# Attention scores in 32-row tiles of the array, with the row maxima added by an opening matmul

### What is the reference?

```python
# layer A, on xn = layernorm(x)
q, k, v = (xn @ Wq), (xn @ Wk), (xn @ Wv)            # (8, 256, 16 heads, 8)
attn = softmax(einsum('nqhd,nkhd->nqkh', q, k) / sqrt(8), over keys)
x = x + xn + einsum('nqkh,nkhd->nqhd', attn, v).reshape(8, 256, 128) @ Wout
# layer B, on xn = layernorm(x)
q, k, v = xn @ Wq + bq, xn @ Wk + bk, xn @ Wv + bv
q, k = rotary(q), rotary(k)
ao = softmax(q k^T / sqrt(8)) v
x1 = layernorm(xn + ao @ Wo + bo) * g1 + be1
comb = renormalised top 2 of softmax(x1 @ Wg + bg)   # 8 experts
y = gelu(x1 @ W1[e] + b1[e]) @ W2[e] + b2[e]         # 128 -> 512 -> 128
x = x + layernorm(x1 + sum_e comb[e] * y[e]) * g2 + be2
```

### What does the change do?

The two stacks, of queries and of keys with zero rows, become one stack without zeros: head j of a group has the 24 rows of its three products at partitions 32 j. The scores of a head, both times, use 24 contraction rows in the array's row tile at 32 j. The row maxima are no longer rows of the stack. They stand in a tile of their own, and a matmul with 16 contraction rows and 512 columns, whose weights are a selector of ones, opens the bank in which the two score matmuls then accumulate. The order of heads in main becomes the natural one, and the columns of Wv and the rows of Wout and Wo are permuted on the host for it. Maxima are transposed by two full transposes in place of four 32-column matmuls, and copied out by one instruction in place of four. The parts are written to DRAM by four transfers and read by twelve with runs of 4 KB, in place of one and fifteen. The expert stage has its own tiles for the split hidden values. The memsets and the rows of ones of the old key stack are gone.

```diff
-        qstack = [sb(f"qstack{i}", [P, GROUPS, SEQ], F32R) for i in range(3)]
-        kstack = [sb(f"kstack{i}", [P, HEADS, SEQ], F32R) for i in range(3)]
+        stack = [sb(f"stack{i}", [P, 2, GROUPS, SEQ], F32R) for i in range(3)]
+        hidden_hi, hidden_lo = sb("hidden_hi", [P, 8, TB], F32R), sb("hidden_lo", [P, 8, TB], F32R)
...
-        mt = sb("mt", [P, GROUPS, QT, SLOT], F32R)
+        mt = sb("mt", [P, 2, QT, GH, SLOT], F32R)
+        mrow = [sb(f"mrow{i}", [P, SEQ], F32R) for i in range(2)]
...
# the load, on SyncE
-                        slots = ((0, 0), (1, 0), (0, 1))
-                        for slot, (part, _) in enumerate(slots):
-                            r = SLOT * slot
-                            src = parts_dram[load % 2, :, part, 0, :].rearrange("(g r) t -> r g t", g=GROUPS)
-                            sp.dma_start(qstack[load % 3][r:r + SLOT].bitcast(F32), src).then_inc(stack_in[load % 3][0], 16)
-                        dst = kstack[load % 3][:].bitcast(F32).rearrange("p (g j) t -> p j g t", j=GH)
+                        src = parts_dram[load % 2].rearrange("(j d) c g t -> j d c (g t)", j=GH)
                         for j in range(GH):
-                            for slot, (_, part) in enumerate(slots):
-                                rj = SLOT * slot + HD * j
-                                src = parts_dram[load % 2, :, part, 1, :].rearrange("(g j d) t -> j d g t", g=GROUPS, j=GH)
-                                sp.dma_start(dst[rj:rj + HD, j], src[j]).then_inc(stack_in[load % 3][j], 16)
+                            for slot, cols in enumerate((slice(1, 4, 2), slice(0, 4, 3), slice(1, 3))):
+                                r = SLOT * j + HD * slot
+                                sp.dma_start(stack[load % 3][r:r + HD].bitcast(F32).rearrange("r n g t -> r n (g t)"), src[j, :, cols]).then_inc(stack_in[load % 3][j], 16)
...
-                        sp.dma_start(parts_dram[front % 2], parts[:].bitcast(F32)).then_inc(parts_out[front % 2], 16)
+                        for g in range(GROUPS):
+                            src = parts[SLOT * g:SLOT * g + SLOT].bitcast(F32).rearrange("p n c t -> p (n c) t")
+                            sp.dma_start(parts_dram[front % 2, :, :, g], src).then_inc(parts_out[front % 2], 16)
...
# mid_scores, on TensorE
-                            mm = nc.tensor.matmul(row_bank(mid, h)[:, i * SEQ:i * SEQ + SEQ], q[0:BIAS_ROW, h // GH, i * P:i * P + P],
-                                                  k[0:BIAS_ROW, h, :], start=True, stop=True)
+                        g, r = h // GH, SLOT * (h % GH)
+                        rows = stack[mid % 3][r:r + ROWS_QK]
+                        for i in range(QT):
+                            mm = nc.tensor.matmul(row_bank(mid, h)[:, i * SEQ:i * SEQ + SEQ], rows[:, 0, g, i * P:i * P + P], rows[:, 1, g, :],
+                                                  start=True, stop=True, tile_position=(r, 0))
...
# max_rows, on TensorE
-                                mm = nc.tensor.matmul(front_bank[at:at + SLOT, 0:P], mt[:, 2 * half + g, i, :].bitcast(F32), ident[:],
-                                                      start=True, stop=True, tile_position=(0, at))
+                            mm = nc.tensor.transpose(front_bank[:, i * P:i * P + P], mt[:, half, i].bitcast(F32).rearrange("p j c -> p (j c)"), ident[:])
...
# main_scores, on TensorE
-                        for i in range(QT):
-                            mm = nc.tensor.matmul(st_bank[n % 3][:, i * SEQ:i * SEQ + SEQ], kstack[main % 3][:, head, i * P:i * P + P],
-                                                  qstack[main % 3][:, head // GH, :], start=True, stop=True)
+                        rows, bank = stack[main % 3][r:r + ROWS_QK], st_bank[n % 3]
+                        nc.tensor.matmul(bank[:].rearrange("p (i t) -> p i t", i=QT), sel[r:r + ROWS_MAX, h % HALF, :],
+                                         mrow[h // HALF][r:r + ROWS_MAX, :].unsqueeze(1).broadcast_to([ROWS_MAX, QT, SEQ]),
+                                         start=True, stop=False, tile_position=(r, 0))
+                        for i in range(QT):
+                            mm = nc.tensor.matmul(bank[:, i * SEQ:i * SEQ + SEQ], rows[:, 1, g, i * P:i * P + P], rows[:, 0, g, :],
+                                                  start=False, stop=(i == QT - 1), tile_position=(r, 0))
...
# max_rows, on ScalarE
-                        for g in range(2):
-                            for i in range(QT):
-                                at = SLOT * (QT * g + i)
-                                last = nc.scalar.activation(qstack[t % 3][BIAS_ROW:P, 2 * half + g, i * P:i * P + P],
-                                                            front_bank[at:at + SLOT, 0:P], ACT.Copy)
-                        last.then_inc(mrow_taken, 1)
+                        nc.scalar.activation(mrow[half][:], front_bank[:, 0:SEQ], ACT.Copy).then_inc(mrow_taken, 1)
...
# VectorE, in the fill
-                    nc.vector.memset(kstack[i][0:BIAS_ROW].bitcast(F32).rearrange("p h t -> p (h t)"), 0.0).then_inc(set_k[i], 1)
...
# split_max, on GpSimd
-                        link(nc.gpsimd.tensor_scalar(cols[:, :, :, :, 0], src, 1.0, 1.0, ALU.mult, ALU.mult))
-                        nc.gpsimd.tensor_tensor(cols[:, :, :, :, 1], src, cols[:, :, :, :, 0].bitcast(F32), ALU.subtract).then_inc(mt_ready, 1)
+                        for i in range(QT):
+                            last = nc.gpsimd.tensor_scalar(cols[:, i, :, :, 0], src[:, i].unsqueeze(1).broadcast_to([P, GH, HALF]), 1.0, 1.0, ALU.mult, ALU.mult)
+                        link(last)
+                        for i in range(QT):
+                            last = nc.gpsimd.tensor_tensor(cols[:, i, :, :, 1], src[:, i].unsqueeze(1).broadcast_to([P, GH, HALF]),
+                                                           cols[:, i, :, :, 0].bitcast(F32), ALU.subtract)
+                        last.then_inc(mt_ready, 1)
```

More of the change, by code:

```diff
@@ L56 @@
 SLOT = 32
-BIAS_ROW = 3 * SLOT
+TERMS = 3
+ROWS_QK = TERMS * HD
+HALF = HEADS // 2
+ROWS_MAX = 2 * HALF
 VCOLS = HD + 1
@@ L67 @@
 SWAP_HALVES = [(i // HD) * HD + (i % HD + HD // 2) % HD for i in range(QUAD)]
-def main_head(n):
-    return 2 * (GH * (n // (2 * GH)) + n % GH) + n // GH % 2
 def build(nc, x_in, wq_a, wk_a, wv_a, wout_a, wq_b, bq, wk_b, bk, wv_b, bv, wo_b, bo, wg, bg, w1, b1, w2, b2,
@@ L78, in build @@
     out_tiles = out.rearrange("b (t p) d -> p (b t) d", p=P)
-    parts_dram = nc.dram_tensor("qk_parts", (2, P, 2, 2, SEQ), F32, kind="Internal").ap()
+    parts_dram = nc.dram_tensor("qk_parts", (2, SLOT, 4, GROUPS, SEQ), F32, kind="Internal").ap()
     comb_dram = nc.dram_tensor("gate_weights", (EXPERTS, TOKENS), F32, kind="Internal").ap()
@@ L114, in build @@
         w_split = sem("w_split")
-        set_v, set_pv, set_rows = sem("set_v"), sem("set_pv"), sem("set_rows")
-        set_k = [sem(f"set_k{i}") for i in range(3)]
+        set_v, set_pv, sel_ready = sem("set_v"), sem("set_pv"), sem("sel_ready")
         vec_t, vecs_ready = sem("vec_t"), sem("vecs_ready")
@@ L146, in build @@
         cos, sin = rope[:, 0], rope[:, 1]
-        one_rows = sb("one_rows", [P, HEADS])
+        sel_rows = sb("sel_rows", [P, HALF])
+        sel = sb("sel", [P, HALF, P], F32R)
         mv = sb("mv", [P, QT, 2])
@@ L178, in stack_count @@
         def stack_count(t, j):
-            return 16 * (6 if j == 0 else 3) * (t // 3 + 1)
+            return 16 * TERMS * (t // 3 + 1)
         def row_bank(t, h):
@@ L200, in pieces @@
             return [flat[:, i * TB:i * TB + TB] for i in range(n)]
-        x1h, x1l = zip(pieces(parts, 2), pieces(qstack[2], 2))
+        x1h, x1l = zip(pieces(parts, 2), pieces(stack[2], 2))
         in_probs = pieces(probs, NP)
         hidden = pieces(qk, 1) + pieces(qkp, 1) + in_probs[6:8]
-        hh, hl = pieces(kstack[1], NS), pieces(kstack[2], NS)
-        weight = [w.bitcast(F32) for w in pieces(kstack[0], NBC)]
+        hh, hl = pieces(hidden_hi, NS), pieces(hidden_lo, NS)
+        weight = [w.bitcast(F32) for w in pieces(stack[0], 4) + pieces(stack[1], 4)]
         term, acc = in_probs[0:2], in_probs[2:4]
         xf = [t.rearrange("p (i d) -> p i d", i=BT) for t in in_probs[4:6]]
-        combT = [w_raw[0][0:EXPERTS], w_raw[1][0:EXPERTS], pieces(rope, 1)[0][0:EXPERTS], sb("combT_last", [EXPERTS, TB])[:]]
+        combT = [w_raw[0][0:EXPERTS], w_raw[1][0:EXPERTS], pieces(rope, 1)[0][0:EXPERTS], pieces(zT, 1)[0][0:EXPERTS]]
         rank = sb("rank", [P, EXPERTS])
@@ L259, in _ @@
                             sp.wait_ge(st_ready, HEADS * (load - 2))
-                        if load < 3:
-                            sp.wait_ge(set_k[load], 1)
-                        sp.wait_ge(parts_out[load % 2], 16 * (load // 2 + 1))
-                        slots = ((0, 0), (1, 0), (0, 1))
-                        for slot, (part, _) in enumerate(slots):
-                            r = SLOT * slot
```

(79 more changed lines are left out.)

### What does the profiler show before the change?

One profiled execution on the slowest core, in us unless ns is written; L12 is line 12 of the kernel. 1 busy time (PEld: TensorE's weight loads), 2 busy tenths in 40 slices (PEclk: granted clock), 3 DMA queues, 4 the chain that ended last, 5 costly groups with the idle time before them and its releaser, 6 DMA issues.

```text
span 521.1 us, 10264 instructions
## 1 busy us (share of the span) xinstructions
PE 472.0 (91%) x3473; PEld 355.6 (68%) x3473; DVE 429.6 (82%) x829; ACT 321.6 (62%) x635; POOL 239.2 (46%) x369
## 2 busy tenths in 40 slices
PE   2589999999999999999999899879987998899883
PEld 1377777777777777777776578657765776677661
DVE  3586777777777787777778789999999999999996
ACT  4738778787887878787877865525443444344430
POOL 7644554336686767876533206432233222322222
PEclk9989999999999999999999999989999999999997
DMA  3553354333433243324310091101004300260010
GB/s 106 140 160 87 119 128 122 102 82 62 123 102 85 61 121 95 89 62 122 112 53 1 6 161 42 36 26 40 2 0 102 81 3 0 79 105 1 1 40 20
DMA packets 33803, 37.53 MB, mean 72 GB/s; under 512 B 4108, under 2 KB 26552, under 8 KB 33752
## 3 DMA queue, kind: packets, MB, share of 16 engines
q1 hardware_dynamic: 33720, 36.88, 27.7%
q0 software_dynamic: 32, 0.00, 0.0%
HBM read 27.36 MB, written 9.50 MB: 71 GB/s over the span
## 4 chain that ended last, share of the span: by engine, by line
PE 55%; DVE 20%; issue 16%; DMA 2%; POOL 2%; ACT 2%; SPq 1%; DVEq 0%; POOLq 0%; ACTq 0%
PE bank L471 14%; PE bank L493 12%; PE bank L434 11%; DVE kstack L792 9%; DVE probs L806 4%; PE bank L342 4%; PE bank L354 4%; PE bank L413 3%; DVE negmax L895 2%; PE bank L453 2%; DVE probs L838 1%; PE bank L522 1%; PE bank L509 1%; DVE kstack L794 1%; DMA x<-L_attn_x 1%
## 5 line engine op out<-in xcount | busy, mean ns | idle before, releaser
L895 DVE TENSOR_REDUCE negmax<-bank 128x2 f32<-128x512 f32 x256 | 169.5, 685 | 64.1 <-PE bank L434 63.8
L636 ACT ACTIVATE probs<-bank 128x512 f32<-128x512 f32 x256 | 144.6, 596 | 28.4 <-PE bank L471 26.9
L471 PE MATMUL bank<-qstack,kstack 128*128 128x256 f32 x512 | 121.9, 321 | 1.2 <-DVE negmax L895 0.8
L354 PE MATMUL bank<-kstack,w2h 128*128 128x512 f32 x256 | 104.7, 410 | 19.3 <-DVE probs L806 16.6
L434 PE MATMUL bank<-kstack,qstack 96*128 96x256 f32 x512 | 106.2, 292 | 3.0 <-DMA kstack<-qk_parts 1.3
L471 PEld LDWEIGHTS bank<-qstack,kstack 128*128 128x128 f32 x512 | 78.6, 191 | 35.2 <-ACT probs L636 20.5
L995 POOL TENSOR_TENSOR probs<-probs 128x512 f32<-128x512 f32 x27 | 36.8, 1363 | 114.0 <-DVE probs L806 114.0
L434 PEld LDWEIGHTS bank<-kstack,qstack 96*128 96x128 f32 x512 | 80.8, 195 | 6.9 <-issue 3.0
L354 PEld LDWEIGHTS bank<-kstack,w2h 128*128 128x128 f32 x256 | 48.3, 189 | 42.6 <-DVE probs L806 27.4
L598 ACT ACTIVATE probs<-bank,vecs 128x512 f32<-128x512 f32 x64 | 44.0, 689 | 45.7 <-PE bank L342 42.3
L493 PE MATMUL bank<-probs,vones 128*18 128x256 f32 x1024 | 67.8, 382 | 1.0 <-ACT probs L636 1.0
(11 more groups left out here) (130 smaller groups left out, 716.7 us busy)
## 6 DMA issues: line engine op xcount, KB each, us to landing
qk_parts<-parts SPq DMA_DIRECT2D x16, 512.0 KB, 2.9
kstack<-gate_weights SPq DMA_DIRECT2D x32, 256.0 KB, 4.8
qstack<-qk_parts SPq DMA_DIRECT2D x48, 128.0 KB
kstack<-qk_parts SPq DMA_DIRECT2D x192, 32.0 KB
w_raw<-L_ffn_W SPq DMA_DIRECT2D x16, 256.0 KB, 3.6
out<-probs SPq DMA_DIRECT2D x8, 128.0 KB, 1.8
x<-L_attn_x SPq DMA_DIRECT2D x1, 896.0 KB, 5.5
x<-L_attn_x SPq DMA_DIRECT2D x1, 128.0 KB, 2.1
```

What stands on the lines that cost most here:

```text
L354: mm = nc.tensor.matmul(y_bank[n % 2][:], w[:, e, c, :], v[k % NS], start=(c == 0 and i == 0), stop=(c == FC - 1 and i == 2))
L471: mm = nc.tensor.matmul(st_bank[n % 3][:, i * SEQ:i * SEQ + SEQ], kstack[main % 3][:, head, i * P:i * P + P], qstack[main % 3][:, head // ...
L636: nc.scalar.activation(probs[:, n % NP].rearrange("p i t -> p (i t)"), st_bank[n % 3][:], ACT.Exp, scale=SCALE).then_inc(exp_done, 1)
L895: nc.vector.tensor_reduce(negmax[mid % 2][:, h, :], row_bank(mid, h)[:].rearrange("p (i t) -> p i t", i=QT), AX.X, ALU.max, negate=True).t ...
```

### What were the times without the change?

| what | before |
|---|---|
| time, median of 3 (lowest to highest) | 522.96 us (522.57 to 523.3) |
| span of the profiled execution, first to last instruction | 521.1 us |
| PE busy | 472.0 us (91%) |
| DVE busy | 429.6 us (82%) |
| ACT busy | 321.6 us (62%) |
| POOL busy | 239.2 us (46%) |
| granted TensorE clock, mean | 0.987 |
| DMA packets; moved | 33803; 37.53 MB |

### What happened to the run time?

Run time went up by 60.6%.

| what | before | after |
|---|---|---|
| time, median | 522.99 us (522.57 to 523.3) | 840.12 us (839.16 to 841.48) |
| ratio, with its 95% interval | | 1.6063 [1.6036, 1.609] |
| span of the profiled execution | 521.1 us | 838.7 us |
| PE busy | 472.0 us (91%) | 788.0 us (94%) |
| DVE busy | 429.6 us (82%) | 429.1 us (51%) |

What follows compares the result with a forecast made beforehand. The prediction took TensorE to bound attention: 523 us before, plus 60 for opening matmuls, minus 30 for overlap, plus 12 for changes between tiles and array, minus 3 for the fill, gave 562 us, between 535 and 595.

Steps and rivals of the forecast that it cites:

- TensorE sets the pace in attention: Attention, 150 to 210 us: TensorE busy 59.31 of 60 us, so cheaper ScalarE row copies and shorter transfers buy almost nothing.
- Rows don't matter to a matmul's time: Score matmuls: 128 contraction rows or fewer don't set the time, about 0.12 us per 256 columns; dropping zero rows saves nothing.
- The opening matmul costs 60 us: Start of each head: row maxima become a matmul over 512 columns, 0.233 us for each of 256 heads, adding 60 us.
- Changes between tiles and the array: About seven full-array groups per step: 0.19 us per change, up to 21 us over 16 steps, 12 us counted.
- Overlap between neighbouring heads gives 30 us: Between heads: the opening matmul may run beside the previous head's last 256 columns, 0.118 us times 256, 30 us back.
- The fill gets 3 us shorter: Fill before attention: it loses its memsets and some transfers, saving perhaps 3 us.

### Why was the prediction wrong?

The prediction was 562 us, between 535 and 595. The kernel took 840.12 us. The main cause is TensorE's clock: with the scores in 32-row tiles it stays at 1.2 GHz through attention, up to about 612 us, where the kernel before has 2.4 GHz, and so every matmul there, also those that the change doesn't touch, takes about twice as long. A values group (the 16 matmuls of probabilities and values for four heads) went from 0.99 to 1.84 us and the projection of queries and keys from 0.86 to 2.00 us; a task of layer A went from 16.51 to 36.93 us. With all score matmuls, the opening one too, put back on 128 rows and the rest of the change kept, the kernel took 578.1 us; its scores are then sums over four heads, so its output is another one, but the count and the columns of its matmuls are the same.

**TensorE sets the pace in attention: right.** It was busy 59.31 of 60 us before and 59.89 of 60 after. VectorE's 429 us and ScalarE's 307 us stayed out of the way, and nothing shows that the cheaper copies and the transfers bought time.

**Rows don't matter to a matmul's time: the step that failed.** The reading was drawn from the two row matmuls of a head, a pair on 96 rows, that take as long as its two main matmuls on 128 (0.24 us), and was carried on to 24 and 16 rows. At a given clock it holds: at 1.2 GHz a pair that follows its like takes 0.43 us on 24 rows, on 64 and, in the first microseconds of the kernel before, on 128. But in this kernel the clock went with the rows. In the kernel before, cut to 32 rows for its scores and with nothing else changed in layout or order, attention ran at 1.2 GHz and the kernel took 769.49 us. Cut to 64 rows it took 614.88 us, and the clock moved between both levels. Whether the number of rows or the height of the tile decides isn't shown. The prediction took every duration from rows at 2.4 GHz and never asked if that level would stay. The trace of before held a warning that the level can differ: in its fill, pairs took up to 0.80 us, latency counted, and only later 0.40.

In the Trainium skill the page "TensorE: Matmul & The Clock Gate", section "What's actually happening", says that the throttled clock is the default and that activity releases it. The two levels agree with the traces here. Busy time alone didn't release it here, though: in the changed kernel with only its row matmuls put back on 128 rows (943.4 us) TensorE was busy 300.00 of 300 us at a granted clock of 0.50.

**The opening matmul costs 60 us: right in size.** In the run with all scores on 128 rows it takes 0.23 us per head when it follows another full-array matmul, and that kernel took 54 us more than the one before, with what the rest of the change gives and takes included.

**Changes between tiles and the array: right in kind, too small at 2.4 GHz, and not the cause.** The prediction took 0.19 us for each full-array group between tiles and counted 12 us. The kernel before with its scores cut to 64 rows shows both sides of such a group: the projection takes 1.06 instead of 0.87 us, and the pair behind it 0.43 instead of 0.24, so 0.38 us for the two. A task of layer A takes 18.63 us there at 2.4 GHz against 16.51 us before; as an estimate the changes are so worth about 34 us over 16 tasks and not 12. A tile matmul put into every head of the kernel before cost 0.33 us per head all told, and from about 66 us on the clock held 2.4 GHz; that kernel took 609.79 us. So changes alone don't explain the lower clock. A part in it isn't ruled out, as that kernel stood at 0.50 from about 35 to 66 us and the kernel before for 3.4 us only. The Trainium skill's page "TensorEngine Tiling (Array Packing)", section "Key Properties", says that a change of the tiling mode drains TensorE. The trace agrees with 0.43 us for a pair right after a change and 0.24 us elsewhere.

**Overlap between neighbouring heads gives 30 us: larger where it occurs, but much rarer.** The prediction let every opening matmul start beside the last 256 columns of the head before, and no sooner. The changed kernel's timeline has the next head's opening matmul starting 10 ns after the first main matmul, ahead of three matmuls that precede it in the program (start, duration; L460 is the opening matmul, L464 a main and L427 a row matmul):

```profile
321.03 0.79 PE L460 MATMUL bank<-mrow,sel 16*128 16x512 f32 x1
321.62 0.41 PE L464 MATMUL bank<-stack 24*128 24x256 f32 x1
321.63 0.79 PE L460 MATMUL bank<-mrow,sel 16*128 16x512 f32 x1
321.83 0.41 PE L464 MATMUL bank<-stack 24*128 24x256 f32 x1
322.05 0.41 PE L427 MATMUL bank<-stack 24*128 24x256 f32 x1
322.22 0.41 PE L464 MATMUL bank<-stack 24*128 24x256 f32 x1
```

Two heads that follow each other without a group of another tiling between them took 2.17 us (321.10 to 323.27 in the chain of waits). One after the other they would be 2 x 6 x 0.213 us and 0.29 us for the change ahead of them, 2.85 us. But in the task of layer A from 304.61 to 341.54 us only 4 of 16 opening matmuls follow a head so; the other 12 come behind such a group. There all overlaps together save about 2.3 us, and over 16 tasks that is, as an estimate, some 36 us at the lower clock and half of it, 18 us, at the upper.

**The fill gets 3 us shorter: wrong sign, small.** The first main matmul starts at 41.4 us, and before it started at 34.95 us. The scores' first rows come in twelve transfers whose issue takes 6 us, and the first full run of row matmuls starts at 32.0 us.

**What the change would have taken at 2.4 GHz** was not measured, as no run kept the tiles and that level together throughout. As an estimate: in the kernel cut to 64 rows a task of layer A takes 32.34 us at the lower level and 18.63 at the upper (1.74 times), so the changed kernel's 36.93 us would be about 21.3 us, against 16.51 before. If all of attention up to 612 us shrinks by that factor, the kernel takes about 600 us. So about 240 us of the loss of 317 come from the clock. The other 77 us or so are what the sum had put at 39: besides the clock, the terms for the changes and for the overlap were mis-sized, and without the clock's fall the kernel would have come out near the upper end of the range and not at 562 us.

### What carries over to other kernels?

Before a matmul is moved from 128 rows to a 32-row tile, ask what clock the durations were read at and what will hold it there: in the kernel before the zero rows cost nothing and TensorE stood at 2.4 GHz, while the changed kernel in its tiles took 262 us more than with the same matmuls on 128 rows. When a matmul that a change doesn't touch becomes about twice as long, suspect the clock, also where the granted clock reads 1.00; compare such a matmul first. A full share of busy time was no sign of the upper level in these runs.

### What did the runs show of the hardware?

- TensorE busy for 300.00 of 300 us at a granted clock of 0.50, with the opening and main scores in 32-row tiles and the row scores on 128 rows. With 64 rows for all scores of the kernel before, attention ran at 1.00 and at 0.50 in different stretches (190 to 210 us and 270 to 290 us).
- The granted clock can read 1.00 where the durations say 1.2 GHz: in the changed kernel through attention to about 612 us, ahead of the first clock record in the trace. The same values group takes 1.84 us there and at a recorded 0.50.
- Matmuls in different row tiles didn't keep to program order in these traces. With row and main matmuls in different tiles the row pair ran beside the opening matmul, 10 ns after its start and ahead of the main pair that precedes it in the program, and the kernel took 748.29 instead of 840.12 us. The Trainium skill's page "TensorE: Matmul & The Clock Gate", section "The mechanism", has matmuls start and end strictly in the order of the program; in these traces they don't, and the measurement decides.
